# First norm on ScalarE by quarters, projections without roots and with row-tiled bias products, attention weights' diagonal cleared by GpSimd

**Trace summary.** The page is one execution under the profiler, slowest core; times in us unless marked ns, Lnnn a source line. Parts: engine busy times, 40 slices in busy tenths (PEclk is TensorE's granted clock), DMA queues, the critical chain, the costliest instruction groups (busy, mean ns, idle before and its releaser), DMA issues. The chain is left out here.

```text
span 3356.7 us, 75252 instructions
## 1 busy us (share of the span) xinstructions
PE 2850.5 (85%) x28197; PEld 1970.8 (59%) x28197; DVE 2508.2 (75%) x4548; ACT 1629.7 (49%) x3792; POOL 1236.0 (37%) x1897
## 2 busy tenths in 40 slices
PE   0466999676999999999999999999685659999888
PEld 0354444464777777777777777777574633333323
DVE  8897788894887868787787867876597447777775
ACT  1234999684333433443334443334285425555554
POOL 0000223212565656656565655655474230000000
PEclk9877999797999999999999999999798869999999
DMA  2001665684133132313313232322386221111111
GB/s 57 1 0 41 223 241 241 246 279 108 43 72 69 46 73 66 79 39 80 70 40 78 66 79 39 78 62 64 104 289 202 75 48 20 29 20 20 23 25 28
DMA packets 487650, 290.86 MB, mean 87 GB/s; under 512 B 402899, under 2 KB 447507, under 8 KB 478483
## 3 DMA queue, kind: packets, MB, share of 16 engines
q1 hardware_dynamic: 478070, 256.64, 28.4%
q10 hardware_dynamic: 4608, 16.78, 1.6%
q0 software_dynamic: 4608, 12.59, 1.1%
HBM read 155.92 MB, written 129.99 MB: 85 GB/s over the span
## 5 line engine op out<-in xcount | busy, mean ns | idle before, releaser
L2455 DVE TENSOR_REDUCE mx<-banks 128x2 f32<-128x1024 f32 (+3 forms) x384 | 358.2, 955 | 148.0 <-PE banks L1878 81.5
L2146 ACT ACTIVATE probs<-banks 128x1024 f32<-128x1024 f32 (+3 forms) x384 | 309.8, 810 | 263.4 <-PE banks L1903 150.0
L1131 ACT COPY xs<-banks 64x64 f32<-64x64 f32 (+2 forms) x640 | 166.1, 260 | 397.8 <-PE banks L963 394.8
L832 POOL TENSOR_SCALAR xc<-xc,halves 128x64 f32<-128x64 f32 (+1 forms) x256 | 193.0, 754 | 363.3 <-DVE xc L1311 350.7
L963 PE MATMUL banks<-xc,ssm 64*64 64x16 f32 (+2 forms) x5120 | 250.8, 217 | 36.1 <-issue 34.3
L963 PEld LDWEIGHTS banks<-xc,ssm 64*64 64x64 f32 x5120 | 210.5, 135 | 115.7 <-issue 56.8
L1757 PE MATMUL banks<-wproj,xnT 128*128 128x512 f32 x512 | 265.0, 599 | 0.6 <-DVEq L484 0.6
L1311 DVE SCALAR_TENSOR_TENSOR xc<-xc,halves,banks 64x64 f32<-64x64 f32 (+1 forms) x512 | 160.3, 313 | 112.7 <-PE banks L974 106.7
L1121 ACT COPY ssm<-banks 16x64 f32<-16x64 f32 (+2 forms) x896 | 215.9, 241 | 52.7 <-PE banks L935 40.5
L1156 ACT COPY ah<-banks 128x768 f32<-128x768 f32 x128 | 102.2, 798 | 260.8 <-PE banks L995 260.8
L1620 POOL TENSOR_TENSOR prj_sq<-prj 128x1024 f32<-128x1024 f32 x32 | 77.6, 2424 | 368.1 <-ACT prj L2030 368.1
(11 more groups left out here) (364 smaller groups left out, 6728.8 us busy)
## 6 DMA issues: line engine op xcount, KB each, us to landing
proj_s<-prj SPq DMA_DIRECT2D x32, 2048.0 KB, 6.8
qkv_t<-proj_s SPq DMA_DIRECT2D x32, 1536.0 KB
ka<-proj_s ACTq DMA_DIRECT2D x32, 512.0 KB, 5.0
mem_s<-o_sb SPq DMA_DIRECT2D x32, 512.0 KB, 2.6
om<-mem_s SPq DMA_DIRECT2D x32, 512.0 KB, 3.9
om<-proj_s SPq DMA_DIRECT2D x32, 512.0 KB, 4.9
nblk_s<-ssa POOLq DMA_DIRECT2D x32, 256.0 KB, 4.1
blk_s<-res SPq DMA_DIRECT2D x16, 512.0 KB, 4.1
```

Of the source, the lines that this page charges most:

```text
L832: pool.tensor_scalar(inverse_of(k, lv + 1)[:, :, w:2 * w], inverse_of(k, lv), halves[:, lv, 1:2], None, ALU.mult).then_inc(half_set, 1)
L1131: last = act.copy(xs[right, k % 2, 0:4 * (SUB << lv)], products(k, lv, out_)[right, :])
L2146: act.activation(probs[:, s % 2, :, at:at + w], slot_of((kind, s, k))[:, :, 0:w], ACT.Exp, scale=D1 ** -0.5).then_inc(b_read, 1)
L2455: dve.tensor_reduce(mx[:, s % 2, c, :, t:t + 1].rearrange("p e a -> p (e a)"), slot_of((kind, s, k))[:, :, 0:w], AX, ALU.max).then_inc(a_r ...
```

**Starting point.**

| what | value |
|---|---|
| median of 3 runs | 3360.46 us (3344.22 to 3363.03) |
| profiled execution, time / span | 3358.61 / 3356.7 us |
| busy in the span | PE 85%, DVE 75%, ACT 49%, POOL 37% |
| 10.5 to 85.3 us: norm, activations to FP4 | DVE 73.77 of 74.80 us, ACT 7.35 |
| 104 to 320 us: FFN | DVE 191.82 of 216.00 us, PE 136.76 |
| 323 to 610 us: projections | PE 284.26 of 287.00 us, ACT 280.02, DVE 227.40, POOL 82.37 |
| 610 to 2350 us: recurrence | PE 1627.56 of 1740.00 us, DVE 1318.38, POOL 956.59 |
| 2720 to 3330 us: attention of layer 1 | PE 521.70 of 610.00 us, DVE 431.29, ACT 322.03, POOL 22.13 |

**Reference program.**

```python
xn = _layernorm(x)                       # first norm
# layer 0: a delta-rule recurrence with 16 heads of 64, and a FFN with FP4 blocks of 16
q, k, v = (_silu(xn @ W + b) for W, b in ((Wq, bq), (Wk, bk), (Wv, bv)))     # 1024 wide each
g = xn @ Wg + bg
q = q * jax.lax.rsqrt(jnp.sum(q * q, -1, keepdims=True) + 1e-06)             # by head
k = k * jax.lax.rsqrt(jnp.sum(k * k, -1, keepdims=True) + 1e-06)
...                                      # the recurrence, its output norm, @ Wo
h = silu(q4(xn) @ q4(w_gate).T) * (q4(xn) @ q4(w_up).T)                      # q4: to FP4 blocks and back
x = x + attn_out + q4(h) @ q4(w_down).T
# layer 1: causal attention with 16 heads of 8, 4 sequences of 1024, and 8 experts, the best one used
xn = _layernorm(x)
attn = where(causal_mask, -inf, einsum('bnhd,blhd->bhnl', q, k))
attn = softmax(SCALE * attn)
x = x + (attn @ v) @ Wp.T + bp + experts(xn)
```

**Change tried.** The first norm goes to ACT in four quarters of eight tiles (sum, mean, centring, squares), with the reciprocal root by POOL's power operation; DVE quantizes the weights first, then scales and quantizes each quarter. In the projections POOL's power operation replaces ACT's root and DVE's reciprocal, and the bias products of four banks are issued one after another, each with 32 rows of the array at a row offset of its own (the bias lies in four copies). In attention the second mask product, for the weights, is dropped; POOL zeroes the part of each exponentiated diagonal block where the key is later than the query, and the value products wait for it. The gathers of the experts' results, issued by POOL ahead of this, are spread over the first eight steps.

```diff
 # sync: loads
-            for c in range(4):
-                sp.dma_start(res[:, 8 * c:8 * c + 8, :], xv[:, 8 * c:8 * c + 8, :]).then_inc(ld, 16)
+            sp.dma_start(res[:, 0:QT, :], xv[:, 0:QT, :]).then_inc(x_in[0], 16)
...
+            for c in range(1, 4):
+                sp.dma_start(res[:, QT * c:QT * c + QT, :], xv[:, QT * c:QT * c + QT, :]).then_inc(x_in[c], 16)
...
-            sp.dma_start(bias3[0:3, :], bias_s).then_inc(bias_in, 16)
+            for r in range(4):
+                sp.dma_start(bias3[32 * r:32 * r + 3, :], bias_s).then_inc(bias_in, 16)
 # gpsimd
+            for c in range(4):
+                mine = slice(QT * c, QT * c + QT)
+                pool.wait_ge(ln0, 3 * c + 3)
+                pool.tensor_scalar(stats[:, 3, mine], stats[:, 2, mine], 1.0 / D, LN_EPS, ALU.mult, ALU.add).then_inc(std_done, 1)
+                pool.wait_ge(std_done, 2 * c + 1)
+                pool.tensor_tensor(stats[:, 3, mine], stats[:, 3, mine], minus_half[:, :], ALU.pow).then_inc(std_done, 1)
...
             for i in range(T + 1):
+                if i == 1:
+                    pool.wait_ge(v_prj, 1)
                 if i >= 1:
-                    pool.wait_ge(v_prj, i + 1)
+                    pool.wait_ge(p_red, 3 * i - 1)
+                    pool.tensor_scalar(prj_f[:, i - 1, 0:2 * H0], prj_n[:, (i - 1) % 2, :], 1e-6, None, ALU.add).then_inc(p_std, 1)
+                    pool.wait_ge(p_std, 2 * i - 1)
+                    pool.tensor_tensor(prj_f[:, i - 1, 0:2 * H0], prj_f[:, i - 1, 0:2 * H0], prj_pow[:, :], ALU.pow).then_inc(p_std, 1)
+                    pool.wait_ge(p_std, 2 * i)
                     pool.tensor_tensor(prj_f[:, i - 1, H0:2 * H0], prj_f[:, i - 1, H0:2 * H0], sb_tok[:, i - 1, :], ALU.mult).then_inc(p_sq, 1)
...
-            for t in range(T):
-                pool.indirect_dma_start(xnT1[:, P * t:P * t + P], None, ys_s[:, :], bass.IndirectOffsetOnAxis(ap=pos_i[:, t:t + 1], axis=0)).then_inc(g_in, 16)
+            for s in range(STEPS1):
+                for j in range(TB):
+                    pool.wait_ge(b_read, UNITS * s + B_UNITS.index((j, j // 4)) + 1)
+                    diagonal = probs[:, s % 2, :, prob_at(j):prob_at(j) + P]
+                    pool.affine_select(out=diagonal, in_=diagonal, compare_op=ALU.is_ge, fill=0.0, base=0,
+                                       pattern=[[0, 2], [1, P]], channel_multiplier=-1).then_inc(diag_cut, 1)
+                for t in range(4 * s, min(4 * s + 4, T)):
+                    pool.indirect_dma_start(xnT1[:, P * t:P * t + P], None, ys_s[:, :], bass.IndirectOffsetOnAxis(ap=pos_i[:, t:t + 1], axis=0)).then_inc(g_in, 16)
 # tensor
-                for n in range(8):
-                    if i:
-                        pe.wait_ge(p_silu, 8 * (i - 1) + n + 1)
-                    pe.matmul(bank[n], xnT[:, P * i:P * i + P], wproj[:, 512 * n:512 * n + 512], start=True, stop=False)
-                    pe.matmul(bank[n], ones3[:, :], bias3[:, 512 * n:512 * n + 512], start=False, stop=True).then_inc(p_mm, 1)
+                for four in (range(4), range(4, 8)):
+                    for n in four:
+                        if i:
+                            pe.wait_ge(p_silu, 8 * (i - 1) + n + 1)
+                        pe.matmul(bank[n], xnT[:, P * i:P * i + P], wproj[:, 512 * n:512 * n + 512], start=True, stop=False)
+                    for n in four:
+                        rows = slice(32 * (n % 4), 32 * (n % 4) + 32)
+                        pe.matmul(bank[n], ones3[rows, :], bias3[rows, 512 * n:512 * n + 512], start=False, stop=True).then_inc(p_mm, 1)
... # for_weights
-                    last = pe.matmul(at[:, e, 0:end - first], k_parts[rows, n, m, P * j:P * j + P], q_less[rows, s % 2, first:end], start=True, stop=(first != P * j))
-                if first == P * j:
-                    for e in range(2):
-                        last = pe.matmul(at[:, e, 0:P], ident_b[:, :], below[:, :], start=False, stop=True)
+                    last = pe.matmul(at[:, e, 0:end - first], k_parts[rows, n, m, P * j:P * j + P], q_less[rows, s % 2, first:end], start=True, stop=True)
... # values
+                pe.wait_ge(diag_cut, TB * s + j + 1)
 # scalar
+            def centre(c):
+                act.wait_ge(x_in[c], 16)
+                tiles = range(QT * c, QT * c + QT)
+                for t in tiles:
+                    last = act.activation(xq[:, t, :], res[:, t, :], ACT.Copy, accum_out=stats[:, 0, t:t + 1])
+                last.then_inc(ln0, 1)
+                act.wait_ge(ln0, 3 * c + 1)
+                act.mul(stats[:, 1, QT * c:QT * c + QT], stats[:, 0, QT * c:QT * c + QT], -1.0 / D).then_inc(ln0, 1)
+                act.wait_ge(ln0, 3 * c + 2)
+                for t in tiles:
+                    act.activation(xn[:, t, :], res[:, t, :], ACT.Identity, bias=stats[:, 1, t:t + 1]).then_inc(x_centred, 1)
+                for t in tiles:
+                    act.wait_ge(x_centred, t + 1)
+                    last = act.activation(xq[:, t, :], xn[:, t, :], ACT.Square, accum_out=stats[:, 2, t:t + 1])
+                last.then_inc(ln0, 1)
...
+            centre(0)
+            for c in range(4):
+                if c < 3:
+                    centre(c + 1)
+                parts_of(c)
+                if c == 2:
+                    keep_weights()
... # projections
                         if n == 2:
                             if i:
-                                act.wait_ge(p_red, 3 * i - 1)
-                                act.activation(prj_n[:, (i - 1) % 2, 1, :], prj_n[:, (i - 1) % 2, 0, :], ACT.Sqrt, bias=prj_eps[:, 0:1]).then_inc(p_std, 1)
+                                act.wait_ge(p_red, 3 * i - 2)
 # vector
-            layernorm(dve, seq, res, xn, xnT, 0)
...
+            w = QT * D
+            for c in range(4):
+                mine, at = slice(QT * c, QT * c + QT), slice(w * c, w * c + w)
+                dve.wait_ge(std_done, 2 * c + 2)
+                dve.tensor_tensor(xn[:, mine, :], xn[:, mine, :], stats[:, 3, mine].unsqueeze(2).to_broadcast([P, QT, D]), ALU.mult).then_inc(norm_done, 1)
+                dve.wait_ge(norm_done, c + 1)
+                quantize(dve, seq, xn[:, mine, :].rearrange("p t d -> p (t d)"), w // BLOCK, ...)
... # projections
-                if i >= 1:
-                    dve.wait_ge(p_std, i)
-                    prc.link(dve.reciprocal(prj_f[:, i - 1, 0:2 * H0], prj_n[:, (i - 1) % 2, 1, :]))
```

More of the change, by code:

```diff
@@ L134, in layer_kernel @@
         fc_top = fc[:, T * D - NW:T * D]
+        minus_half = sb("minus_half", [P, T // 4], scope=s1)
         sW = ExitStack()
@@ L153, in layer_kernel @@
         prj = sb("prj", [P, 4, 4 * HD], scope=s2)
-        prj_n = sb("prj_n", [P, 2, 2, 2 * H0], scope=s2)
+        prj_n = sb("prj_n", [P, 2, 2 * H0], scope=s2)
         prj_f = sb("prj_f", [P, T, 3 * H0], scope=s2)
-        prj_eps = sb("prj_eps", [P, 1], scope=s2)
+        prj_pow = sb("prj_pow", [P, 2 * H0], scope=s2)
         vv = sb("vv", [P, T, H0], scope=s2)
@@ L274, in layer_kernel @@
         above = sb("above", [P, P], BF16, scope=s6)
-        below = sb("below", [P, P], BF16, scope=s6)
         mx = sb("mx", [P, 2, 2, 2, TB], scope=s6)
@@ L463, in layer_kernel @@
         max_split = sem("max_split")
-        bias_sems = [updated, mixed, squared, ratio_set]
-        bias_split, bias_out, bias_in, b_summed = bias_sems
+        bias_sems = [updated, mixed, squared, ratio_set, ratio_root, lam_set, state_set, summed, answered]
+        bias_split, bias_out, bias_in, b_summed = bias_sems[0:4]
+        x_in, ln0, x_centred = [ld] + bias_sems[4:7], bias_sems[7], bias_sems[8]
         ffn_sems = [staged, x_turned, xT_done, gu_done, silu_done, hid_done]
@@ L470, in layer_kernel @@
         ln_sum, ln_mean, ln_centred, ln_var, ld6 = ln_sems[0:5]
+        diag_cut = nrm_in
         parts_out = ln_sems[5:9]
@@ L488, in tile @@
             return buf[:, i, :] if isinstance(i, int) else buf[:, ds(i, 1), :].rearrange("p a d -> p (a d)")
[L491 to L503, removed]
+        QT = T // 4
         FP = T // 2
@@ L1597, in _ @@
             pool.memset(ones3[:, :], 1.0).then_inc(bias_set, 1)
-            pool.wait_ge(xq_done, 1)
+            pool.memset(minus_half[:, :], -0.5).then_inc(const_set, 1)
+            pool.wait_ge(const_set, 5)
+            for c in range(4):
[4 more added lines that the diff above has]
+                pool.tensor_tensor(stats[:, 3, mine], stats[:, 3, mine], minus_half[:, :], ALU.pow).then_inc(std_done, 1)
+            pool.wait_ge(xq_done, 4)
             pool.memset(bias3[:, :], 0.0).then_inc(bias_set, 1)
@@ L1664, in _ @@
             pool.memset(ones_pp[:, :], 1.0).then_inc(mask_set, 1)
-            for m in (above, below):
-                pool.memset(m[:, :], 0.0).then_inc(mask_set, 1)
+            pool.memset(above[:, :], 0.0).then_inc(mask_set, 1)
             pool.memset(vaug[:, :, :, :], 1.0).then_inc(mask_set, 1)
@@ L1669, in _ @@
```

(83 more changed lines are left out.)

**Predicted.** Bounds: VectorE at the start, TensorE and ScalarE both full in the projections, TensorE in attention. The stages follow one another, so gains add: 3360 - 19 - 45 - 40 = 3256 us, range 3215 to 3300.

**After the run.** The kernel now needs 1.5% more time.

The changed kernel takes 3402.36 us (median of 9 runs, 3392.42 to 3414.22) against 3349.71 us for the kernel before (median of 10 runs beside it). With two further runs of the changed kernel taken in, the ratio is 1.0149, 95% interval 1.0129 to 1.017. It is slower by 1.5%.

The account below looks back on a forecast made before the run.

Parts of the forecast that it names:

- The step that failed: Projections: four bias products in separate row groups run together, a tile falls from 8.9 to about 7.4 us; gain about 45 us.
- the strongest way to no gain: Projections: GpSimd's two power operations over 6 us a tile, 64 us lost, end about 3365 us; chance of slower 0.03.
- TensorE's own gain: Projections: about 0.21 us of each bank's 0.38 us bias product is not overlapped; running four together gains about 45 us.
- ScalarE's relief: Projections: two table loads of 1.28 us per tile and the root leave ScalarE, which comes to some 6.5 us a tile.
- Start: First norm before the FFN: its passes go to ScalarE by quarters, VectorE keeps a 4.4 us multiplication; gain 19 us.
- smaller pieces: Start: working by quarters loses some us, as many as the weights' first pass wins.
- the weights' first pass: Start: VectorE's weight quantization no longer meets GpSimd in its first pass, winning some us that offset the smaller pieces.
- Attention: Diagonal's second products go, 69.3 us busy; issue some 0.2 us in 256 units, about 54 us; gain about 40 us.
- waiting for VectorE's maxima: Attention: part of the 54 us comes back as TensorE's waiting, since it already waits 46.6 us there.
- GpSimd's clearing of the diagonal blocks: Attention: two 128 x 128 blocks eight times a 19 us step; GpSimd nearly idle, values come several units later.

**Why the prediction was wrong.**

**The main cause: GpSimd's power operation in the loop of the projections.** A power of 32 numbers per partition takes 5.46 us on GpSimd. It stands between the sum of the squares of k and VectorE's product that scales q, k and v, and VectorE takes the next tile's sum only after that product, so a tile costs the whole chain, 12.42 us, where it took 8.9 before. The stage went from 283.0 to 381.4 us. With a multiplication in the place of the power (which leaves the reciprocal root out), and all else as changed, the stage took 250.3 us and the kernel 3253.6 us, against 3402.4. With ScalarE's root put back instead, the kernel took 3282.7 us. Either takes away the whole loss and makes the kernel faster than before (3348.1 us beside these runs).

**The step that failed.** The prediction said: if the bias products run together, a tile falls from 8.9 to about 7.4 us on TensorE, "just above VectorE's 227.4/32 = 7.1 us", and the stage gains 45 us. It compared the engines' busy sums and took the operation that replaces the root as free, although no row priced it; in its place the stage lost 98.4 us. It did name the power operation as the strongest way to no gain (two of them a tile, over 6 us together, 2 us of waiting, 3365 us in the end), but gave every outcome that is not faster 0.06 together. Two things were too small there. The power operation, one a tile and below the 6 us, does not have to exceed what TensorE needs for a tile, since the chain adds to it GpSimd's 0.5 us, the scaling product and the sum; a tile grew by 3.5 us. And the scaling product itself grew from 3.35 to 5.03 us, because GpSimd squares v just as it starts; with the squares of v on ScalarE it took 3.36 us and the stage fell from 381.4 to 331.1 us. Taking the sum of k ahead of the scaling product opens the chain, but then GpSimd is busy 10.9 us of a tile's 11.06, and the kernel took 3353.0 us.

**TensorE's own gain was mis-sized too.** Without the power operation the stage gained 32.7 us, not 45: TensorE was busy all 250.3 us, 7.9 us a tile. Two banks that follow one another in the kernel before, and two groups of four banks in the changed one (start us, us):

```profile
443.12 1.02 PE L1757 MATMUL banks<-wproj,xnT 128*128 128x512 f32 x2
443.98 0.38 PE L1758 MATMUL banks<-bias,ones 128*128 128x512 bf16 x1
444.19 1.02 PE L1757 MATMUL banks<-wproj,xnT 128*128 128x512 f32 x2
```

```profile
507.43 3.70 PE L1768 MATMUL banks<-wproj,xnT 128*128 128x512 f32 x8
...
511.06 0.39 PE L1771 MATMUL banks<-bias,ones 32*128 32x512 bf16 x4
...
511.38 1.13 PE L1768 MATMUL banks<-wproj,xnT 128*128 128x512 f32 x2
```

The groups of four start 3.95 us apart (507.43 and 511.38 us), where four single banks took 4 x 1.075 = 4.30 in the kernel before. The f32 parts, eight instructions 0.43 us apart, are 3.44 us of both, so four bias products went from 0.86 to 0.51 us, not to a quarter. "TensorE: Matmul & The Clock Gate" of the Trainium skill, section "Why this matters for your kernels", gives 3.07 times for four such row tiles. The trace shows them running together (four in 0.40 us, where one took 0.38), but the stage gets 1.7 times for the bias part. What the change from the f32 products to the bias products and back costs is within that; no run shows it alone.

**ScalarE's relief** (two table loads and the root gone) was right: 6.5 us a tile were forecast, and ScalarE is busy 190 us in the stage after, 5.9 us a tile, where it was 279 before. With the root back, ScalarE is full again, and the bias products by fours gain only 2.5 us in the stage.

**Start: the size was right, in part by luck.** The forecast of 19 us was the norm's passes off VectorE, 23.4 less 4.4 us, with the loss by smaller pieces made good by the weights' first pass alone; the FFN begins 20.8 us earlier. The pieces lost 8.3 us (four quarters of 16.0 us take 64.1, where the forecast's sum leaves 74.8 - 19.0 = 55.8). Against that the weights' quantization won 3.3 us (19.5 in place of 22.8), VectorE started 3.2 us earlier (at 7.4 us, on the weights), and the weights' transposes, which now run beside the quarters, no longer stand before the FFN (3.7 us). The last two were not in the forecast.

**Attention: right in total, not in how it was split.** Some 54 us of products were dropped, 14 of them expected back as waiting for VectorE's maxima, so 40 us of gain; the stretch fell by 43.9 us. In the trace TensorE's busy time there fell by 42.8 us (518.1 to 475.3) and its idle time stayed (92.3 and 91.1 us). Its waits for the maxima did not grow (67.0 us, then 63.1); those for ScalarE's weights did (1.9 to 15.4). Busy times rest on modelled ends, so how much of the 54 us came back is not shown. GpSimd's clearing of the diagonal blocks, 0.41 us a time, ended only 1.3 us of TensorE's waits, as forecast.

So the three gains that the prediction added up, 19, 45 and 40 us, came out as 20.8 gained, 98.4 lost and 43.9 gained, and the other stretches add up to 0.1 us. The sum also started from 3360 us, the median of three runs, where the kernel before took 3349.7 us beside the changed one.

**What to carry to other kernels.**

An operation that no row of the profile prices needs a price before it goes into a chain that every tile passes; cheap arithmetic on an engine says nothing of its power function, here 22 times a multiplication of the same shape (5.457 and 0.252 us). A stage's time is not the largest busy sum: follow the chain from a tile's result back to the next tile's input, in the order in which each engine issues its instructions. An engine that is nearly idle is not free for its neighbour: look at what runs at the same time on GpSimd and VectorE.

**What the runs showed of the hardware.**

GpSimd's power operation took 5.457 us for 128 x 32 numbers; the multiplication of 128 x 32 took 0.252 us. For 128 x 8 at the start the power took 1.68 us where it began while VectorE was in an operation that reads one tile (the first quarter of the runs with the root back and with the multiplication), and 2.6 to 2.8 us where it began beside a VectorE operation that reads two. The 5.457 and the 1.68 us give about 0.16 us for each further column ((5.457 - 1.68) / 24), an estimate.

GpSimd and VectorE held each other up, whichever came second. With GpSimd's squares of v ahead, they took 1.89 us and the scaling product 5.03; with the product ahead, it took 3.35 us and the squares 2.43 (kernel before) or 2.82 us (the multiplication in place of the power); an addition of 0.295 us issued during the product took 3.29. VectorE's sums, which read one tile, stayed at 1.20 to 1.22 us. "SBUF — State Buffer" of the Trainium skill, section "Who interferes with whom", says that a VectorE instruction with two SBUF inputs contends with a GpSimd instruction that reads SBUF and that the order of issue decides which of them blocks. The traces agree: the scaling product that came second took 1.68 us longer, and the squares, which began 0.08 us before it, ran on for 1.81 us.
